# A fused decoder layer on one core: head pairs on 128 rows, constant products in front, direct mixer output

**Profile.** How to read it: one execution, slowest core, us unless ns; L and a number is a source line. 1 busy time by engine, 2 the same in 40 slices (tenths; PEclk the granted TensorE clock), 3 DMA queues, 4 the chain that set the end, 5 groups by cost and what they waited for, 6 DMA issues and landing times.

```text
span 317.6 us, 5659 instructions
## 1 busy us (share of the span) xinstructions
PE 270.0 (85%) x1590; PEld 215.7 (68%) x1590; DVE 203.5 (64%) x773; ACT 187.3 (59%) x398; POOL 120.9 (38%) x169
## 2 busy tenths in 40 slices
PE   0999999888988999998999899885569999999800
PEld 0985848456575868896988798764357788787600
DVE  1481527457394889989898989899567544344306
ACT  1336556455659679876777578562275677677600
POOL 7239756533020100100730271054106777766620
PEclk9999999999999999999999999998578999999955
DMA  6999999100002422000100010001221133420138
GB/s 164 362 218 194 208 200 191 22 0 0 2 0 100 148 85 68 1 1 2 42 27 1 10 58 3 2 25 42 62 60 50 53 106 105 104 67 24 39 120 282
DMA packets 32525, 25.81 MB, mean 81 GB/s; under 512 B 3101, under 2 KB 29026, under 8 KB 32240
## 3 DMA queue, kind: packets, MB, share of 16 engines
q1 hardware_dynamic: 28112, 20.17, 28.3%
q0 software_dynamic: 2272, 4.24, 4.1%
q10 hardware_dynamic: 2112, 1.05, 1.1%
HBM read 11.58 MB, written 14.32 MB: 82 GB/s over the span
## 4 chain that ended last, share of the span: by engine, by line
PE 56%; DVE 26%; issue 6%; DMA 6%; POOL 3%; ACT 2%; SPq 0%; DVEq 0%; POOLq 0%
PE num L1142 9%; DVE X L874 9%; PE bank L246 6%; PE bank L1105 5%; PE bank L247 4%; PE bank L248 4%; PE num L1234 4%; PE num L1083 3%; PE bank L1017 3%; POOL expert_out L515 2%; PE bank L1010 2%; PE bank L1048 2%; PE num L246 2%; PE num L1010 2%; DMA wkv_sb<-in_wkv 2%
## 5 line engine op out<-in xcount | busy, mean ns | idle before, releaser
L1142 PEld LDWEIGHTS num<-kvw_sb,q 128*128 128x128 f32 x512 | 66.1, 192 | 16.5 <-ACT q L531 7.1
L874 DVE SCALAR_TENSOR_TENSOR X<-num,rden,X 128x128 f32<-128x128 f32 x256 | 72.1, 344 | 6.9 <-DVE rden L870 0.5
L1142 PE MATMUL num<-kvw_sb,q 128*128 128x130 f32 x512 | 70.0, 280 | 6.0 <-DVE X L874 5.9
L495 POOL DMA_INDIRECT dispatched<-rows,slot_i x32 | 31.3, 979 | 56.0 <-DVE slot_i L947 47.1
L622 ACT ACTIVATE relu_z<-bank 128x512 f32<-128x512 f32 x64 | 38.0, 593 | 20.4 <-PE bank L248 20.1
L515 POOL DMA_INDIRECT expert_out<-yo,xb x39 | 38.1, 976 | 28.8 <-ACT yo L662 15.7
L531 ACT ACTIVATE q<-relu_z 128x512 f32<-128x512 f32 x64 | 40.4, 632 | 5.7
L246 PE MATMUL bank<-y2T_hi,feat_hi 128*128 128x512 f32 x64 | 30.9, 482 | 1.3 <-ACT relu_z L622 1.1
L989 DVE TENSOR_TENSOR hid<-bank,silu_g 128x256 f32<-128x256 f32 x39 | 16.5, 423 | 17.8 <-ACT silu_g L654 17.4
L1234 PE MATMUL num<-wd_sb,hT 128*128 x156 | 25.2, 286 | 1.0 <-ACT yo L662 0.8
L248 PE MATMUL bank<-y2T_hi,feat_lo 128*128 128x512 f32 x64 | 25.3, 396 | 0.0
(11 more groups left out here) (188 smaller groups left out, 521.1 us busy)
## 6 DMA issues: line engine op xcount, KB each, us to landing
dispatched<-pad_row SPq DMA_DIRECT2D x3, 2795.0 KB, 35.1
xb<-dispatched SPq DMA_DIRECT2D x39, 65.0 KB, 1.9
wgu_raw<-in_wgu SPq DMA_DIRECT2D x8, 256.0 KB, 2.9
y_back<-expert_out SPq DMA_DIRECT2D x4, 512.0 KB, 4.9
X<-in_x ACTq DMA_DIRECT2D x4, 256.0 KB, 7.2
wkv_sb<-in_wkv SPq DMA_DIRECT2D x4, 256.0 KB, 7.4
wqo_sb<-in_wqo SPq DMA_DIRECT2D x1, 1024.0 KB, 9.1
wd_sb<-in_wd SPq DMA_DIRECT2D x1, 1024.0 KB, 4.8
```

Of the source, the lines that this page charges most:

```text
L495: g.indirect_dma_start(out=xs, out_offset=bass.IndirectOffsetOnAxis(ap=slot_i[:, t, k:k + 1], axis=0), in_=rows[:, k, t, :], in_offset=Non ...
L874: v.scalar_tensor_tensor(tile_of(n, t), banks[:, t // 2, t % 2, 0:P], rden[:, h % 2, t:t + 1], tile_of(n, t), ALU.mult, ALU.add).then_inc( ...
L1142: nc.tensor.matmul(num[:, 2 * (h % 2) + t // 2, HA * (t % 2):HA * (t % 2 + 1)], q[:, h % 4, part], kvw_h, start=True, stop=True).then_inc( ...
```

**Timings so far.**

- median of 3 runs: 317.52 us (316.41 to 320.21)
- profiled execution, its own time: 319.37 us
- its span: 317.6 us
- TensorE busy (matmul): 270.0 us, 85%
- VectorE / ScalarE / GpSimd busy: 203.5 / 187.3 / 120.9 us
- chain of waits, share by engine: PE 56%, DVE 26%, issue 6%, DMA 6%, POOL 3%, ACT 2%

**Task.**

```python
xn = layernorm(x); n1 = xn / (rms(xn) + 1e-8)
u, v = silu(n1 @ Wu.T + bu), silu(n1 @ Wv.T + bv)      # 256 wide
o = u * causal_conv_over_batch(v, coef)                # 4 taps, one per earlier batch
x = x + xn + o @ Wo.T + bo                             # the mixer
y = layernorm(x)                                       # cross attention, per head h:
kp = relu(ratio * (ctx @ Wk[h]) @ proj.T) + 1e-3
qp = relu(ratio * (y @ Wq[h]) @ proj.T) + 1e-3
kvs, ks = kp.T @ (ctx @ Wv[h]), kp.sum(0)
x = x + sum_h (qp @ kvs) / (qp @ ks) @ Wo[h]
x = x + moe_top2_of_8(layernorm(x))                    # 256 wide experts
```

**Change tried.** Weights are laid out with two heads on 128 partitions. The projection and the output weights are held block-diagonally, with zeros elsewhere, so that one matmul folds two heads. Nine products of a constant tile come ahead of the folds. Keys' weights are loaded first and alone; X is loaded partly by SyncE. The mixer output is made with positions on rows; its bias is added to X by GpSimd. The first norm's scales are computed for each batch by itself, and so are its moments. The first key features of a batch are made ahead of the product of acc and u of the batch before.

```diff
         @block.sync
-            sp.dma_start(projT_sb[:, :], projT).then_inc(ld_proj, 16)
             for g in range(NG):
-                sp.dma_start(wkv_sb[:, G * g:G * (g + 1), :], wkv[:, G * g:G * (g + 1), :]).then_inc(ld_wkv[g], 16)
-            sp.dma_start(ctxT_sb[:, :], ctxT).then_inc(ld_ctx, 16)
-            sp.dma_start(wqo_sb[:, :, :], wqo).then_inc(ld_wqo, 16)
+                part = slice(G // 2 * g, G // 2 * (g + 1))
+                sp.dma_start(wk_sb[:, part, :], wk[:, part, :]).then_inc(ld_wk[g], 16)
+            for i in range(2):
+                part = slice(G * i, G * (i + 1))
+                sp.dma_start(wv_sb[:, part, :], wv[:, part, :]).then_inc(ld_wvo[i], 16)
+                sp.dma_start(wo_sb[0:DH, part, 0:P], wo[0:DH, part, :]).then_inc(ld_wvo[i], 16)
+                sp.dma_start(wo_sb[DH:P, part, P:2 * P], wo[DH:P, part, :]).then_inc(ld_wvo[i], 16)
             sp.dma_start(wuv_sb[:, :], wuv).then_inc(ld_wuv, 16)
+            sp.dma_start(X[:, TPB:2 * TPB, :], x_view[1, :, :, :]).then_inc(ld_x[1], 16)
...
+            sp.dma_start(wq_sb[:, :, :], wq).then_inc(ld_wq, 16)
+            for n in range(2, NB):
+                sp.dma_start(X[:, TPB * n:TPB * (n + 1), :], x_view[n, :, :, :]).then_inc(ld_x[n], 16)
...
         @block.gpsimd
-            pool.wait_ge(moments_done, TPB)
-            ln1_chain(slice(0, TPB), 2)
-            pool.wait_ge(moments_done, TILES)
-            ln1_chain(slice(TPB, TILES), LN1_STEPS + 2)
+            def scales(n):
+                pool.wait_ge(moments_done, TPB * (n + 1))
+                ln1_chain(slice(TPB * n, TPB * (n + 1)), LN1_STEPS * n + 2)
+            scales(0)
...
+            def shortcut(n):
...
+                g.tensor_tensor(X[:, TPB * n:TPB * (n + 1), :], X[:, TPB * n:TPB * (n + 1), :],
+                                bias_o[:, :].unsqueeze(1).broadcast_to([P, TPB, P]), ALU.add).then_inc(biased, 1)
...
             for n in range(NB):
                 if n == 0:
-                    pool.wait_ge(ln1_step, 2 * LN1_STEPS + 2)
...
+                    scales(1)
+                if n + 1 < NB:
+                    first_norm(n + 1)
+                shortcut(n)
                 if n:
                     ln2(n - 1)
+                if n + 2 < NB:
+                    scales(n + 2)
         @block.scalar
-            for n in range(NB):
-                act.dma_start(X[:, TPB * n:TPB * (n + 1), :], x_view[n, :, :, :]).then_inc(ld_x[n], 16)
+            act.dma_start(projT_sb[0:DH, 0:M], projT).then_inc(ld_proj, 16)
+            act.dma_start(projT_sb[DH:P, M:2 * M], projT).then_inc(ld_proj, 16)
+            act.dma_start(X[:, 0:TPB, :], x_view[0, :, :, :]).then_inc(ld_x[0], 16)
+            act.dma_start(ctxT_sb[:, :], ctxT).then_inc(ld_ctx, 16)
...
-            def mixer_output(n):
-                act.wait_ge(o_full, n + 1)
...
-                a.activation(outT[:, :], o_bank, ACT.Identity, bias=bias_o[:, 0:1]).then_inc(outT_done, 1)
         @block.vector
+            v.memset(warm[:, :], 1.0).then_inc(warm_set, 1)
+            v.memset(projT_sb[0:DH, M:2 * M], 0.0).then_inc(apart, 1)
+            v.memset(projT_sb[DH:P, 0:M], 0.0).then_inc(apart, 1)
+            v.memset(wo_sb[0:DH, :, P:2 * P], 0.0).then_inc(apart, 1)
+            v.memset(wo_sb[DH:P, :, 0:P], 0.0).then_inc(apart, 1)
             first_moments(0)
-            wk_low(0)
-            wk_low(1)
-            first_moments(1)
...
             def residual(n):
-                dve.wait_ge(t_full, t_job("out", n) + 1)
-                dve.wait_ge(shortcut_done, TPB * (n + 1))
+                dve.wait_ge(o_full, n + 1)
+                dve.wait_ge(biased, n + 1)
                 part = X[:, TPB * n:TPB * (n + 1), :].rearrange("p t c -> p (t c)")
-                v.tensor_tensor(part, part, t_bank, ALU.add).then_inc(t_free, 1)
+                v.tensor_tensor(part, part, o_bank, ALU.add).then_inc(o_free, 1)
...
+            keys(0, 0)
             for n in range(NB):
-                keys(0)
-                keys(1)
+                if n == 0:
+                    first_moments(1)
+                keys(n, 1)
+                if n == 0:
+                    first_moments(2)
...
+                if n + 1 < NB:
+                    keys(n + 1, 0)
                 dve.wait_ge(conv_step, steps[0])
                 v.tensor_tensor(acc[:, n % 2, :, :], acc[:, n % 2, :, :], u_sb[:, :, :], ALU.mult).then_inc(o_prod, 1)
         # TensorE
+            pe.wait_ge(warm_set, 1)
+            for i in range(WARM):    # 9
+                nc.tensor.matmul(t_bank, warm[:, 0:P], warm[:, :], start=True, stop=True)
             def project(ps, w, g):
-                for h in range(G * g, G * (g + 1)):
-                    last = nc.tensor.matmul(ps[:, M * (h % G):M * (h % G + 1)], w[0:DH, h, :], projT_sb[:, :],
+                for i in range(G // 2):
+                    last = nc.tensor.matmul(ps[:, 2 * M * i:2 * M * (i + 1)], w[:, G // 2 * g + i, :], projT_sb[:, :],
...
             for g in range(NG):
+                pe.wait_ge(ld_wvo[g // 2], 48)
                 pe.wait_ge(wk_lo_done, g + 1)
-                for h in range(G * g, G * (g + 1)):
-                    last = nc.tensor.matmul(fold_bank[g][:, P * (h % G):P * (h % G + 1)], wkv_sb[DH:P, h, :],
-                                            wqo_sb[DH:P, h, :], start=True, stop=True)
+                for i in range(G // 2):
+                    last = nc.tensor.matmul(fold_bank[g][:, 2 * P * i:2 * P * (i + 1)], wv_sb[:, G // 2 * g + i, :],
+                                            wo_sb[:, G // 2 * g + i, :], start=True, stop=True)
...
-            def out_back(n):
...
             def mixer_out(n):
...
-                for j in range(2):
-                    last = nc.tensor.matmul(o_bank, woa_sb[:, j, :], acc[:, n % 2, j, :], start=j == 0, stop=j == 1)
+                for t in range(TPB):
+                    part = slice(P * t, P * (t + 1))
+                    for j in range(2):
+                        last = nc.tensor.matmul(o_bank[:, part], acc[:, n % 2, j, part], woa_sb[:, j, :],
+                                                start=j == 0, stop=j == 1)
```

More of the change, by code:

```diff
@@ L53, with decoder_kernel @@
 NO_DEST = TOPK * TOKENS
-def decoder_kernel(nc, x, ctxT, wuv, bu, bv, woaT, bo, coef, wkv, wqo, projT, router, wgu, wd,
+def decoder_kernel(nc, x, ctxT, wuv, bu, bv, woaT, bo, coef, wk, wv, wq, wo, projT, router, wgu, wd,
                    out, xs, ys):
@@ L66, in decoder_kernel @@
         X = sb("X", [P, TILES, P])
-        bias_o = sb("bias_o", [P, 1])
+        bias_o = sb("bias_o", [P, P])
         woa_sb = sb("woa_sb", [P, 2, P])
@@ L75, in decoder_kernel @@
         router_sb = sb("router_sb", [P, E])
-        outT = sb("outT", [P, POS])
         y2 = sb("y2", [P, TPB, P])
@@ L103, in decoder_kernel @@
             wuv_sb = sa("wuv_sb", [P, 2 * D1])
-            projT_sb = sa("projT_sb", [DH, M])
-            wkv_sb = sa("wkv_sb", [P, H, P])
-            wqo_sb = sa("wqo_sb", [P, H, P])
+            projT_sb = sa("projT_sb", [P, 2 * M])
+            wk_sb = sa("wk_sb", [P, H // 2, P])
+            wv_sb = sa("wv_sb", [P, H // 2, P])
+            wq_sb = sa("wq_sb", [P, H // 2, P])
+            wo_sb = sa("wo_sb", [P, H // 2, 2 * P])
+            warm = sa("warm", [P, POS], BF16)
             key_hi = sa("key_hi", [P, H * M], F32R)
@@ L188, in decoder_kernel @@
         ld_x = [sem(f"ld_x{n}") for n in range(NB)]
-        ld_proj, ld_wqo, ld_ctx, ld_wuv = map(sem, ("ld_proj", "ld_wqo", "ld_ctx", "ld_wuv"))
-        ld_wkv = [sem(f"ld_wkv{g}") for g in range(NG)]
-        ld_small, ld_woa, ld_wd = map(sem, ("ld_small", "ld_woa", "ld_wd"))
+        ld_proj, ld_ctx, ld_wuv = map(sem, ("ld_proj", "ld_ctx", "ld_wuv"))
+        ld_wk = [sem(f"ld_wk{g}") for g in range(NG)]
+        ld_wvo = [sem(f"ld_wvo{i}") for i in range(2)]
+        ld_wq = sem("ld_wq")
+        warm_set, apart = sem("warm_set"), sem("apart")
+        ld_small, ld_biaso, ld_woa, ld_wd = map(sem, ("ld_small", "ld_biaso", "ld_woa", "ld_wd"))
         ld_moe = [sem("ld_moe_even"), sem("ld_moe_odd")]
@@ L203, in decoder_kernel @@
         wq_full, wq_hi_done, wq_lo_done = sem("wq_full"), sem("wq_hi_done"), sem("wq_lo_done")
-        xn_done, shortcut_done = sem("xn_done"), sem("shortcut_done")
+        xn_done, shortcut_done, biased = sem("xn_done"), sem("shortcut_done"), sem("biased")
         uv_full, uv_evac = sem("uv_full"), sem("uv_evac")
@@ L209, in decoder_kernel @@
         conv_step, o_prod = sem("conv_step"), sem("o_prod")
-        o_full, outT_done = sem("o_full"), sem("outT_done")
+        o_full, o_free = sem("o_full"), sem("o_free")
         ln2_stats, ln2_moments, ln2_step, y2_done, y2T_hi_done = map(sem, ("ln2_stats", "ln2_moments", "ln2_step", "y2_done", "y2T_hi_done"))
@@ L239, in t_job @@
             for m in range(1, NB):
-                order += [("xn", m), ("out", m - 1), ("y2", m - 1)]
-            order += [("out", NB - 1), ("y2", NB - 1)]
```

(148 more changed lines are left out.)

**Estimate beforehand.** The prediction took TensorE as the front stage's chain, waiting for weights and folding slowly. Its terms, 9 + 2.5 + 4 + 0.5, made about 16 us, of which 15.5 was kept: 302 us, range 297 to 309.

**After the run.** Faster: a run takes 3.3% less time than it did.

The changed kernel takes 308.44 us, median of 10 runs (307.11 to 311.38), against 319.24 us for the kernel before, median of 10 runs (the first three of them had a median of 317.52 us). The ratio is 0.967, 95% interval 0.964 to 0.971: 10.8 us faster. The profiled execution took 310.68 us, its span is 308.9 us.

A forecast was written before the change was run, and what follows sets the result against it.

The forecast's parts named there:

- The front terms: Front stage: 9 us from context work starting earlier, plus 2.5 us from products and transposes no longer at half speed.
- The batches: Front stage's batches: about 4 us from key features made first at three boundaries, plus 0.5 us.
- Folds faster and earlier: Start of front stage: fast 128-row folds and earlier key weights start context work near 12.5 us, not 21.68; 9 us.
- The 2.5 us counted for products that ran slow before 26 us: Front stage on TensorE: products and transposes that ran at half speed until 26 us give 2.5 us more.
- Batch boundaries: Key features come before DVE's multiply of acc: 1.2 to 1.6 us saved, three times, about 4 us.
- GpSimd does more per batch but keeps up: Front stage's batches: GpSimd takes on more work per batch yet keeps up; no loss was counted.
- the way to 325 us: Slower case: late small weight loads, TensorE slow through batch 0, batch 1 waiting for GpSimd's norm scales; about 325 us, chance 0.03.
- Mixer output and paired query folds: Front stage's batches: direct mixer output about even, paired query folds save about 0.2 us a batch; 0.5 in the sum.

**Why the prediction came out right, and where a step of it failed.**

**The outcome and its cause.** The kernel became 10.8 us faster, of 319.24, because its front stage ends 9.8 us earlier. That is 8.0 us up to batch 0's u and v products and 1.8 us from there on. The second number is what is left of about 7.5 us won in the batches when 5.7 us are lost at one wait for GpSimd. The last 1.0 us of the 10.8 is not explained.

302 us was forecast, 15.5 us less than the 317.52 first measured; the measured 308.44 lies near the upper end of the range of 297 to 309. That it lies inside is partly luck, for the misses offset each other. The front terms were 3.5 us too large (11.5 forecast, 8.0 measured), and the loss to GpSimd, 5.7 us, was put at nothing. The batches gave 7.5 us where 4.5 were counted.

**Folds faster and earlier: the mechanism held, and its size was 8.0 us, not 11.5.** It was said that TensorE would fold at the fast rate on 128 rows and that context products would start near 12.5 us instead of 21.68. They started at 12.95. With the nine constant products left out and one head to a matmul on 64 rows again (half of the heads left out), the u and v products started at 25.18 us, against 18.84 in the changed kernel and 26.81 before. So 6.3 us come with the two-head folds and the constant products together. The other 1.6 us come with the rest of the change: the folds start at 5.77 us there and at 7.97 before, which fits the smaller key-weight loads, but these were not undone by themselves. Leaving out the nine constant products alone gave 309.43 us, 1.0 more, with intervals that overlap and a front stage that ended 0.7 us earlier; no effect of theirs on the time is shown. One-head folds on 64 rows ran 13.6 us at the slow rate in the kernel before; two-head folds without the constant products were fast for about their second half.

**The 2.5 us counted for products that ran slow before 26 us: not gained.** The chain of the kernel before gives about 2.1 us for them, and they went to two new waits, 0.95 us for xn and 1.16 for kp. xn waits for X's first load and GpSimd's scales. The change itself made these later: X's load stands behind two others on its queue and landed at 7.58 us, where VectorE could start on it at 3.87 before, and the scales were ready at 14.36 us in place of 10.61. VectorE then makes xn and a low part of folded weights (1.20 us) ahead of kp. The saving was added up along the old chain, without asking what would be next, and the new place of X's load was not counted.

**Batch boundaries: the mechanism held, at about its size.** It was said that making the key features ahead of the product of acc and u would save 1.2 to 1.6 us at each of three boundaries, about 4 us. With GpSimd's wait out of the way, putting them back made each boundary 1.1 to 1.3 us longer, the last mixer output 3.8 us later and the kernel 5.25 us slower (302.17 to 307.42). In the kernel before, TensorE's wait for kp was 1.01 us at most at a boundary, less than the 1.22 us of VectorE's product from which the forecast went.

**"GpSimd does more per batch but keeps up": this step failed.** In the kernel before, GpSimd waited 26.0 us for the second norm's moments, in three waits, so it was always early. In the changed kernel its gaps there were gone. The shortcut of batch 0, its bias (1.29 us), batch 2's scales (31.16 to 38.81 us) and batch 2's first norm (3.13 us) come one after another. Batch 1's shortcut and bias (3.10 and 1.26 us) then stand ahead of the scale of batch 0's second norm, whose moments had been ready since 37.8 us. TensorE waited 3.42 us for it. The granted clock fell to 0.50, and the matmuls from 49.13 to about 54.5 us ran at half rate, which cost 2.3 us more: 5.7 us in all. The same work with the second norm's scale first in each batch took 302.17 us, 6.3 us less, with no such wait. So it was the order and not the amount. That this comes so near to the forecast of 302 is again the offset of the two other misses. The prediction had named a wait for GpSimd's scales, but only as part of the way to 325 us, with a chance of 0.03, and it summed GpSimd's work without its place in the queue.

**Mixer output and paired query folds: more than said.** The mixer output was put at about even and the query folds at 0.2 us a batch, 0.5 us in all. With the key features late, a batch takes 17.9 us where it took 18.65 before (41.75 to 60.40), and from batch 0's u and v products to the last mixer output it is 3.0 us less in all (67.87 against 70.85). By the timelines a mixer output with its transposes took 2.14 us before and takes 1.78 now, and the query folds 1.09 and 0.86. These two give 0.6 us a batch; the rest of the 3.0 us stays open, and the two were not run apart.

**What is left open.** In the profiles the expert stage from its first to last silu took 71.5 us in the changed kernel, 70.6 before, 69.3 with the scale ahead of the shortcut, 69.2 with the scale first, and 70.9 with the key features late besides, with the granted clock dipping there in each. No run here isolates this; it is why differences of 1 us between these kernels are not read as effects.

The Trainium skill, in "TensorE: Matmul & The Clock Gate", section "Part 1: The HAM clock gate", says that the slow clock is the default and activity releases it. The rise at 54.5 us after renewed work agrees, and so does the fall around the 3.42 us wait. The 13.6 us of one-head folds without a break at the slow rate do not agree with it as it stands, and here the measurement decides.

**What to carry to other kernels.**

When a chain is shortened, follow each engine's queue again in its new order, above all the engine that had idle time before: ask of every result that another engine waits for what stands ahead of it and does not need to. A wait on TensorE can cost more than its length by the slow clock behind it: here a batch with a wait of 3.42 us was 5.7 us longer, one with 3.43 us (without the constant products) 4.8, and one with 2.15 us (the scale ahead of the shortcut) 3.3. A gain is often hidden behind the next limit: undoing the faster folds showed 6.3 us at the place and 4.4 us at the end.

**What the hardware showed that was not expected.**

In the kernel before, 64 fold instructions on 64 of 128 rows ran 13.6 us without a break and did not get faster. In the changed kernel with one-head folds on 64 rows put back, the clock fell to 0.50 at a load wait of 2.08 us and stayed there for 7.1 us of such folds; it rose after 128-row matmuls had followed. The one-head folds also write 128 columns an instruction, the two-head ones 256, and no run here tells the one from the other.

A power of 128x4 elements on GpSimd takes 1.04 us, and once 2.21 us while VectorE works on tensors in SBUF (in the changed kernel, timelines of GpSimd and VectorE):

```profile
18.87 1.04 POOL L441 TENSOR_TENSOR ln<-moments,p_half 128x4 f32<-128x4 f32 x1
...
32.59 2.21 POOL L441 TENSOR_TENSOR ln<-moments,p_half 128x4 f32<-128x4 f32 x1
```

```profile
33.04 0.87 DVE L786 TENSOR_SCALAR acc<-v_hist,coef_sb 128x512 f32<-128x512 f32 x2
```

The Trainium skill, in "SBUF — State Buffer", section "Who interferes with whom", says that when VectorE runs in a mode that takes two ports, whichever of the two engines issues first holds the shared pair for the whole instruction and the other blocks. The trace does not show VectorE's mode, and the 1.17 us longer is more than the 0.87 us of VectorE work beside it, so it agrees in direction only; no run here takes the one away from the other. The ten steps of the scales took 5.34 us for batch 1 (18.56 to 23.90) and 7.65 us for batch 2 (31.16 to 38.81), which lies on the way to the 3.42 us wait.
